# Down projection by tokens in five of eight expert passes, and an opening whose token sums run on TensorE

### Which function is being tuned?

```
x = x + 0.5 * ffn(layernorm(x))        # passes 0 to 3, one for each of 4 batches
x = x + attn(layernorm(x))             # the mixer
x = x + 0.5 * ffn(layernorm(x))        # passes 4 to 7

def ffn(h):                            # h: 4 x 1024 tokens x 128
    logits = h.mean(axis=1) @ gate_w   # one choice of experts for a whole batch
    w, i = top_k(softmax(logits), 2);  w = w / w.sum()
    return sum(w[k] * (gelu(h @ w1[i[k]] + b1[i[k]]) @ w2[i[k]] + b2[i[k]]) for k in (0, 1))
```

### What was edited?

Pass 0 takes the token-by-feature form for all eight slots; six of them ran in three products before and two in one. Its transposes back, its output copy, and its splits of hidden blocks and of the second weights are gone; GpSimd now adds its bias to x, as in passes 1 to 4. In the opening, TensorE sums the tokens with a matmul of each normalised tile against a column of ones, with one dummy matmul between tiles and nine instead of five behind the gate; ScalarE copies the turned tiles straight into `z_hi`, in two halves, and VectorE makes `z_lo` from PSUM, in two halves. The sum goes to the gate as a broadcast column, without the tile `zsum_wide`, in all passes. VectorE takes over one small step of GpSimd's in pass 0, the mixer's two powers are taken one after the other, and most places are new.

```diff
-TOKEN_PASSES = (1, 2, 3, 4)
-
-PARTS = {0: 3, 1: 0, 2: 0, 3: 0, 4: 0, 5: 3, 6: 4, 7: 4}
+TOKEN_PASSES = (0, 1, 2, 3, 4)
+
+PARTS = {0: 0, 1: 0, 2: 0, 3: 0, 4: 0, 5: 3, 6: 4, 7: 4}
...
-        "f_norm": {1: 206, 2: 366, 3: 769, 4: 1129, 5: 1489, 6: 1860, 7: 2146},
+        "f_norm": {1: 189, 2: 389, 3: 809, 4: 1149, 5: 1509, 6: 1829, 7: 2166},
...
-        "f_coef": {1: 408, 2: 704, 3: 975, 4: 1333, 5: 1623, 6: 2008, 7: 2333},
+        "f_coef": {1: 372, 2: 825, 3: 972, 4: 1360, 5: 1678, 6: 1991, 7: 2333},
...
-    WARM_EARLY, WARM = 13, 5
+    WARM_EARLY, WARM = 13, 9
     HEADS = 2
-    POOL_STEPS = 4
+    POOL_STEPS = 5
...
+            def turn_first():
+
+                act.wait_ge(f_turned_head, 1)
+                nc.scalar.activation(z_hi[:, 0, 0:HALF], aux_ps[:, 0:HALF], ACT.Copy).then_inc(zhi_head, 1)
+                act.wait_ge(f_turned, 1)
+                nc.scalar.activation(z_hi[:, 0, HALF:], aux_ps[:, HALF:], ACT.Copy).then_inc(zhi_ready, 1)
...
-                if q == 0:
-                    act.wait_ge(f_turned_head, 1)
-                    nc.scalar.activation(f_feat[:, 0:HALF], aux_ps[:, 0:HALF], ACT.Copy,
-                                         accum_out=zsum[:, 0:1]).then_inc(zt_head, 1)
-                    act.wait_ge(f_turned, 1)
-                    nc.scalar.activation(f_feat[:, HALF:], aux_ps[:, HALF:], ACT.Copy,
-                                         accum_out=zsum[:, 1:2]).then_inc(zt_ready, 1)
-                    act.wait_ge(zt_head, 1)
-                else:
-                    nc.scalar.activation(f_feat, aux_ps[:, :], ACT.Copy, accum_out=zsum[:, 0:1]).then_inc(zt_ready, 1)
-                act.wait_ge(zt_ready, q + 1)
+                nc.scalar.activation(f_feat, aux_ps[:, :], ACT.Copy, accum_out=zsum[:, 0:1]).then_inc(zt_ready, 1)
+                act.wait_ge(zt_ready, q)
...
-                chosen.extend(act.value_load(top_i[0:1, k:k + 1], min_val=0, max_val=E - 1) for k in range(TOP))
+                chosen.append(act.value_load(top_i[0:1, 0:1], min_val=0, max_val=E - 1))
...
+                chosen.append(act.value_load(top_i[0:1, 1:2], min_val=0, max_val=E - 1))
...
+                        if slot == 0 and first:
+                            pe.wait_ge(zhi_ready if h else zhi_head, 1)
+                        if slot == 0 and z is z_lo:
+                            pe.wait_ge(zlo_ready, 1 + h)
...
-                nc.tensor.matmul(aux_ps[:, 0:E], zsum_wide[:, :], gate_sb[:, :],
+                nc.tensor.matmul(aux_ps[:, 0:E], zsum[:, 0:1].broadcast_to([P, P]), gate_sb[:, :],
...
-            pre_norm(0)
+            take_aux(zlo_ready, 1, 2)
+            for t in range(NT):
+                pe.wait_ge(f_norm_done, t + 1)
+                last = nc.tensor.matmul(y_ps[:, 0:1], f_tok[:, t, :], ones[:, 0:1], start=t == 0, stop=t == NT - 1)
+                if t == NT - 1:
+                    last.then_inc(zsum_up, 1)
+                last = nc.tensor.transpose(aux_ps[:, t * P:(t + 1) * P], f_tok[:, t, :], ident[:, :])
+                if t % (NT // 2) == NT // 2 - 1:
+                    last.then_inc(f_turned_head if t < NT // 2 else f_turned, 1)
+                if t < NT - 1:
+                    nc.tensor.matmul(hid_ps[:, 0, 0:P // 2], ones[:, :], ones[:, 0:P // 2], start=True, stop=True)
             pe.wait_ge(small_in, 16)
-            pe.wait_ge(zwide_ready, 1)
-            nc.tensor.matmul(y_ps[:, HALF:HALF + E], zsum_wide[:, :], gate_sb[:, :],
+            pe.wait_ge(zsum_ready, 1)
+            nc.tensor.matmul(y_ps[:, HALF:HALF + E], zsum[:, 0:1].broadcast_to([P, P]), gate_sb[:, :],
...
+                    if q == 0:
+                        half = slice(tiles[0], tiles[-1] + 1)
+                        dve.wait_ge(f_aggr_done, half.stop)
+                        V.tensor_scalar(f_ve[:, half], f_mv[:, half, 1], LN_EPS, None, ALU.add).then_inc(f_var_eps, 1)
...
+            def split_z_first(half):
+
+                cols = slice(half * HALF, (half + 1) * HALF)
+                dve.wait_ge(zhi_ready if half else zhi_head, 1)
+                V.tensor_tensor(z_lo[:, 0, cols], aux_ps[:, cols], z_hi[:, 0, cols].bitcast(F32),
+                                ALU.subtract).then_inc(zlo_ready, 1)
...
-            def widen_sum(q):
-                dve.wait_ge(zt_ready, q + 1)
-                if q:
-                    dve.wait_ge(logits_up, q)
-                    V.tensor_scalar(zsum_wide[:, :], ones[:, :], zsum[:, 0:1], None, ALU.mult).then_inc(zwide_ready, 1)
-                else:
-                    dve.wait_ge(zt_head, 1)
-                    V.tensor_scalar(zsum_wide[:, :], ones[:, :], zsum[:, 0:1], zsum[:, 1:2],
-                                    ALU.mult, ALU.add).then_inc(zwide_ready, 1)
+            def keep_sum():
+
+                dve.wait_ge(zsum_up, 1)
+                V.tensor_copy(zsum[:, 0:1], y_ps[:, 0:1]).then_inc(zsum_ready, 1)
...
             pass_stats(0)
             pass_normalise(0)
-            widen_sum(0)
+            split_z_first(0)
+            keep_sum()
             route(0)
-            split_z(0)
+            split_z_first(1)
             split_first()
```

More of the change, by code:

```diff
@@ L43 @@
 DOWN = {False: 98, True: 132}
-TOKEN_PASSES = (1, 2, 3, 4)
-PARTS = {0: 3, 1: 0, 2: 0, 3: 0, 4: 0, 5: 3, 6: 4, 7: 4}
+TOKEN_PASSES = (0, 1, 2, 3, 4)
+PARTS = {0: 0, 1: 0, 2: 0, 3: 0, 4: 0, 5: 3, 6: 4, 7: 4}
 AT = {
     "pe": {
-        "f_norm": {1: 206, 2: 366, 3: 769, 4: 1129, 5: 1489, 6: 1860, 7: 2146},
[L52 to L59, removed]
+        "f_norm": {1: 189, 2: 389, 3: 809, 4: 1149, 5: 1509, 6: 1829, 7: 2166},
+        "f_route": {1: 249, 2: 509, 3: 949, 4: 1189, 5: 1549, 6: 1860, 7: 2186},
+        "m_norm": {0: 489, 1: 869, 2: 1229, 3: 1489},
+        "m_dt": {0: 649, 1: 1029, 2: 1349, 3: 1726},
+        "m_v": {0: 689, 1: 1069, 2: 1409, 3: 1766},
+        "m_gate": {0: 909, 1: 1269, 2: 1589, 3: 1926},
+        "m_heads": {0: 969, 1: 1309, 2: 1669, 3: 2046},
+        "m_out": {0: 989, 1: 1329, 2: 1700, 3: 2066},
+        "y_turn_y": {5: 2206, 6: 2426, 7: 2600},
@@ L60 @@
     },
     "dve": {
[L62 to L69, removed]
@@ L81 @@
[L81 to L89, removed]
@@ L90 @@
[L90 to L96, removed]
@@ L97 @@
-        "y_update": {0: 428, 1: 709, 2: 1026, 3: 1346, 4: 1720, 5: 2315, 6: 2515, 7: 2584},
+        "c_split_rest": {0: 85, 1: 115},
+        "c_proj": {0: 274},
+        "c_pre_lo": {0: 309, 1: 317, 2: 366, 3: 377, 4: 490, 5: 496, 6: 502, 7: 556},
+        "c_mixer": {0: 625},
+        "f_stats": {1: 89, 2: 193, 3: 427, 4: 1039, 5: 1392, 6: 1758, 7: 2091},
+        "f_normalise": {1: 125, 2: 279, 3: 650, 4: 1113, 5: 1493, 6: 1822, 7: 2149},
+        "f_scale_w2": {0: 248, 1: 521, 2: 862, 3: 1185, 4: 1441, 5: 1713, 6: 2054, 7: 2341},
@@ new lines @@
+        "f_split_z": {1: 260, 2: 526, 3: 990, 4: 1217, 5: 1571, 6: 1895, 7: 2261},
+        "f_route": {1: 305, 2: 595, 3: 963, 4: 1202, 5: 1568, 6: 1890, 7: 2202},
+        "f_split_w1": {1: 324},
+        "f_coef": {1: 372, 2: 825, 3: 972, 4: 1360, 5: 1678, 6: 1991, 7: 2333},
+        "f_bias": {5: 1837, 6: 2190, 7: 2383},
+        "m_stats": {0: 400, 1: 751, 2: 1057, 3: 1366},
+        "m_normalise": {0: 453, 1: 842, 2: 1146, 3: 1446},
+        "m_clip": {0: 515, 1: 891, 2: 1260, 3: 1510},
[3 rows of a table added]
+        "m_silu": {0: 611, 1: 998, 2: 1329, 3: 1658},
@@ new lines @@
+        "m_silu_lo": {0: 640, 1: 1018, 2: 1345, 3: 1698},
+        "m_decay": {0: 694, 1: 1075, 2: 1413, 3: 1779},
+        "m_dstep": {0: 737, 1: 1189, 2: 1484, 3: 1914},
+        "m_carry": {0: 778, 1: 1183, 2: 1527, 3: 1912},
+        "m_cos": {0: 779, 1: 1135, 2: 1472, 3: 1814},
+        "m_sin": {0: 802, 1: 1169, 2: 1515, 3: 1869},
+        "m_u": {0: 813, 1: 1206, 2: 1528, 3: 1926},
+        "m_u2": {0: 830, 1: 1228, 2: 1557, 3: 1960},
+        "m_scan": {0: 866, 1: 1241, 2: 1592, 3: 1971},
@@ L98 @@
+        "m_scan2": {0: 930, 1: 1266, 2: 1631, 3: 1995},
+        "m_gated": {0: 975, 1: 1322, 2: 1683, 3: 2061},
+        "m_add": {0: 1007, 1: 1337, 2: 1726, 3: 2076},
+        "s_lo": {40: 1737, 41: 1748, 42: 1806, 44: 1840, 45: 1937, 46: 1948, 48: 2046, 49: 2069, 50: 2123,
+            51: 2178, 52: 2205, 53: 2218, 54: 2278, 55: 2294, 56: 2367, 57: 2388, 58: 2420, 59: 2457, 60: 2482},
+        "y_update": {0: 384, 1: 722, 2: 1028, 3: 1352, 4: 1668, 5: 2315, 6: 2515, 7: 2584},
     },
     "act": {
-        "c_split_rest": {0: 19, 1: 100},
@@ L101 @@
[L101 to L118, removed]
@@ L119 @@
-        "y_out": {0: 356, 5: 1993, 6: 2310, 7: 2540},
+        "c_split_rest": {0: 19, 1: 60},
+        "c_pre_hi": {0: 170, 1: 180, 2: 190, 3: 300, 4: 413, 5: 448, 6: 456, 7: 464},
+        "c_proj_hi": {0: 290},
+        "f_turn": {1: 220, 2: 426, 3: 820, 4: 1140, 5: 1506, 6: 1826, 7: 2150},
+        "f_split_w1": {1: 310},
+        "f_tanh": {1: 340, 2: 746, 3: 933, 4: 1333, 5: 1616, 6: 1946, 7: 2180},
+        "f_split_w2": {5: 1660, 6: 1984, 7: 2300},
```

(101 more changed lines are left out.)

8 lines of the change are left out of this document (removed), and 6 rows, old and new, of the table AT.

### What did one profiled run look like?

One profiled execution on the slowest core, in us unless ns is written; L12 is line 12 of the kernel. 1 busy time (PEld: TensorE's weight loads), 2 busy tenths in 40 slices (PEclk: granted clock), 3 DMA queues, 4 the chain that ended last, 5 costly groups with the idle time before them and its releaser, 6 DMA issues.

```text
span 263.6 us, 4451 instructions
## 1 busy us (share of the span) xinstructions
PE 252.1 (96%) x1442; PEld 211.9 (80%) x1442; DVE 221.6 (84%) x555; ACT 204.6 (78%) x247; POOL 75.9 (29%) x84
## 2 busy tenths in 40 slices
PE   7699997999999999999999999999999999999995
PEld 6477785999979988989978999778866678887885
DVE  3668986979899998999899999899999998666632
ACT  1349899569797977877977968999989877879750
POOL 6130215550295506562015617200314004000000
PEclk9859999999999999999999999999999999999999
DMA  6589237056000061000600000600006000372022
GB/s 192 171 263 332 86 101 298 24 239 261 2 0 0 2 216 46 4 0 0 240 22 1 2 0 0 232 10 2 2 0 216 23 2 0 115 207 80 0 80 80
DMA packets 16630, 23.42 MB, mean 89 GB/s; under 512 B 1184, under 2 KB 11680, under 8 KB 16608
## 3 DMA queue, kind: packets, MB, share of 16 engines
q1 hardware_dynamic: 15296, 22.33, 25.4%
q10 hardware_dynamic: 1232, 0.55, 0.7%
q0 software_dynamic: 80, 0.26, 0.3%
HBM read 16.85 MB, written 6.29 MB: 88 GB/s over the span
## 4 chain that ended last, share of the span: by engine, by line
PE 70%; DVE 10%; issue 7%; ACT 6%; POOL 3%; DMA 1%; ACTq 1%; SPq 0%; DVEq 0%; POOLq 0%
PE hid_ps L830 27%; PE y_ps L856 18%; PE y_ps L881 12%; PE aux_ps L923 3%; PE aux_ps L970 3%; PE aux_ps L1002 2%; PE aux_ps L991 2%; POOL f_rstd L456 1%; PE aux_ps L951 1%; ACT hid L628 1%; ACT late L718 1%; DMA xt<-x_dram 1%; PE hid_ps L900 1%; DVE hid_lo L1194 1%; PE y_ps L900 1%
## 5 line engine op out<-in xcount | busy, mean ns | idle before, releaser
L830 PE MATMUL hid_ps<-z_hi,w_parts 128*128 128x512 f32 x256 | 85.4, 418 | 0.7 <-ACT w_parts L582 0.7
L628 ACT ACTIVATE hid<-hid_ps,w_sb 128x1024 f32<-128x1024 f32 x56 | 61.7, 1111 | 19.1 <-PE hid_ps L830 18.6
L856 PEld LDWEIGHTS y_ps<-w_sb,hid 128*128 128x128 f32 x512 | 61.4, 192 | 4.0 <-issue 1.2
L856 PE MATMUL y_ps<-w_sb,hid 128*128 128x128 f32 x512 | 62.6, 275 | 0.6 <-ACT hid L628 0.6
L830 PEld LDWEIGHTS hid_ps<-z_hi,w_parts 128*128 128x128 f32 x256 | 46.8, 193 | 11.6 <-issue 2.4
L830 PE MATMUL hid_ps<-z_lo,w_parts 128*128 128x512 f32 x128 | 40.9, 402 | 0.0
L1194 DVE TENSOR_TENSOR hid_lo<-hid,hid_hi 128x1024 fp32r<-128x1024 f32 x25 | 30.2, 1220 | 8.2 <-ACT hid_hi L635 8.0
L830 PEld LDWEIGHTS hid_ps<-z_lo,w_parts 128*128 128x128 f32 x128 | 24.6, 192 | 5.8
L635 ACT ACTIVATE hid_hi<-hid 128x1024 fp32r<-128x1024 f32 x25 | 26.1, 1056 | 1.5 <-PE y_ps L881 1.2
L454 POOL TENSOR_SCALAR f_ve<-f_mv 128x8 f32<-128x8 f32 (+1 forms) x9 | 4.5, 495 | 66.0 <-DVE f_mv L1067 66.0
L479 POOL TENSOR_SCALAR bias_tok<-w_sb,coef 128x128 f32<-128x128 f32 x8 | 6.2, 786 | 44.4 <-DVE coef L1163 34.1
(11 more groups left out here) (143 smaller groups left out, 463.3 us busy)
## 6 DMA issues: line engine op xcount, KB each, us to landing
w_parts<-w_split SPq DMA_DIRECT2D x12, 512.0 KB, 3.6
w_split<-mix_tmp SPq DMA_DIRECT2D x8, 512.0 KB, 2.7
w_sb<-wpack_dram SPq DMA_DIRECT2D x8, 322.5 KB, 3.8
w_sb<-wpack_dram SPq DMA_DIRECT2D x8, 258.5 KB, 3.7
late<-wpack_dram SPq DMA_DIRECT2D x2, 1024.0 KB, 7.0
xt<-x_dram SPq DMA_DIRECT2D x3, 512.0 KB, 8.6
out_dram<-xt SPq DMA_DIRECT2D x3, 512.0 KB, 3.3
rope_sb<-rope_dram SPq DMA_DIRECT2D x1, 1024.0 KB, 9.0
```

The lines of the kernel that those rows point to most:

```text
L628: nc.scalar.activation(hid[:, slot % HBUF, :], hid_ps[:, slot % 2, :], ACT.Gelu, bias=bias).then_inc(hid_ready, 1)
L830: last = nc.tensor.matmul(hid_ps[:, slot % 2, cols], w, z[:, q % 2, cols], start=first, stop=end)
L856: last = nc.tensor.matmul(y_ps[:, cols], hid[:, slot % HBUF, cols], w_sb[:, q % 2, k, W2_AT + f * P:W2_AT + (f + 1) * P], start=t == 0 and ...
```

### What were the times without the change?

| what | value |
|---|---|
| time, median of 3 runs | 264.93 us (263.94 to 265.67) |
| the profiled execution: its own time, its span | 265.42 us, 263.6 us |
| TensorE (PE) busy | 252.1 us, 96% |
| VectorE (DVE) busy | 221.6 us, 84% |
| ScalarE (ACT) busy | 204.6 us, 78% |
| GpSimd (POOL) busy | 75.9 us, 29% |
| granted TensorE clock in the first six of 40 slices, tenths | 9, 8, 5, 9, 9, 9 |
| chain that ended last: PE, DVE, issue, ACT | 70%, 10%, 7%, 6% |

### Faster or slower?

New time over old: 0.9897, so faster.

The changed kernel takes 261.81 us (261.23 to 262.38, 4 runs); the kernel before took 264.44 us (263.63 to 265.67, 4 runs). The ratio is 0.9897, with a 95% interval of 0.986 to 0.9934. The profiled executions, 265.42 us before and 262.35 us after, have spans of 263.6 and 260.6 us: 3.0 us between them, where the medians differ by 2.6. All times and traces are of fast runs, except that the profiled execution of one experiment (pass 0 in three parts again, 275.21 us) was a slow one, so that of its trace only what lies behind 125 us, at the full clock, is compared.

A forecast was written before the change was run, and what follows sets the result against it. TensorE's matrix work was taken as the bound, 96% busy over the span; savings of 1.3 + 1.4 + 0.2 + 0.5 = 3.4 us, kept as 3.2, gave 261.7 us, range 259.3 to 264.8.

The forecast's parts named there:

- an earlier start of the up projections: Opening: routing about 1.0 us earlier and 0.3 us less fetching; first up projection near 12.1 instead of 13.4, -1.3 us.
- the clock: TensorE from 13.2 to 20 us: 2.7 us lost at 0.61 of full speed, half counted as regained, -1.4 us.
- the hand-over of pass 0 to pass 1: Pass 0's down projection: six changed slots +2.3 us, output-copy wait and transposes gone -2.5 us; together about nothing, 0.2 summed.
- waits in later passes: Later passes: some 0.5 us saved from waits for the widened sum.
- the first two terms: Opening: first up projection earlier, -1.3 us, and half the clock loss from 13.2 to 20 us regained, -1.4 us.
- a risk, of some 3 us more waiting: Mixer's stretches: newly placed work makes TensorE wait some 3 us more; with half-speed clock in the opening, 266 us.
- follow the last normalised tile directly: Opening: TensorE's token sums come right after the last normalised tile, putting the routing about 1.0 us earlier.
- one expert number less to fetch: Opening, ahead of ScalarE's split of the chosen weights: fetching one number less saves some 0.3 us.
- the forecast's reason: Opening: dummy matmuls between transposes and four more behind fill gaps ahead of the clock's fall; -1.4 us counted.
- their sum of +2.3 and -2.5 us: Pass 0: six slots changing form cost +2.3 us; ScalarE's output-copy wait and the transposes going save 2.5 us.

### Why the time was forecast and its parts were not

**The time.** 261.7 us was forecast, 261.81 measured. The forecast was 3.2 us less than before, from a sum of 1.3 us for an earlier start of the up projections, 1.4 for the clock, 0.2 for the hand-over of pass 0 to pass 1, and 0.5 for waits in later passes. The medians differ by 2.6 us, the spans of the profiled pair by 3.0. In that pair the first two terms together moved the second up projection by +0.04 us, the stretch that holds the hand-over brought 0.66 (which the clock alone can explain), the later passes brought 3.14, and the end took 0.76 back. So the opening and its clock brought 2 us or more less than forecast, the later passes 2.6 more, and the hit of the total is luck.

**The main cause** of the measured gain is the new set of places. From the 27th up projection to the last (64th), the kernel before took 139.89 us and the changed one 137.48, for the same matmuls. With the changed code and the old places this stretch took 139.62 us, and 139.58 when only the later places were the old ones; with the new places and pass 0 in three parts again it took 137.44. So the places make 2.1 us of 2.4 there, and the token-by-feature form of pass 0 nothing, though with the change VectorE has 7.5 us and ScalarE 9.6 us less to do over the span. TensorE goes through the mixers and passes 2 to 7 with one wait of 0.6 us instead of six of 0.2 to 0.6; five of the six came back with the old places, and the sixth, 0.5 us for the widened sum, stayed away, as its tile is gone from the code. The forecast counted of these waits only that for the widened sum, 0.5 us, and named the new places only as a risk, of some 3 us more waiting: that term was mis-sized, at 0.5 for 3.1.

Between the 11th and the 27th up projection the gain is 0.73 us. Three variants with the same places there, with five dummies behind the gate, with none between the tiles, and with the old opening, show 0.70 to 0.73. The kernels with old places were disturbed in this stretch, so it isn't shown which part of the change makes it; the kernel before has one wait of 0.4 us there, for the mixer's rotary product.

**The step that failed: the earlier start.** The forecast had the sums "follow the last normalised tile directly", 1.0 us earlier, and left out what TensorE needs for them. The up projections were to start 1.3 us earlier and started 1.7 us later, at 15.12 instead of 13.41. VectorE normalises a tile in about 0.29 us; TensorE took 0.51 us for a tile with its sum, its transpose and its dummy. So VectorE took the sum at 10.96 us, where it had started to widen it at 10.21 before; the gate's matmul came 0.6 us later (11.27 against 10.70), and nine dummies behind it instead of five, for the most part at half clock, kept TensorE until 15.12, nearly 2 us after the split of the first weights had begun. The other 0.3 us of the step, for one expert number less to fetch, did come: from the gate's matmul to that split it was 2.35 us before and 1.90 after. Without the dummies between the tiles the sum came at 9.78 us, the first up projection at 12.30, and the kernel took 260.07 us. With the whole opening of before in the changed kernel it took 260.68 us. The new opening is no part of the gain that these runs show; by the medians it costs about 1 us as it stands.

The Trainium skill, on the page "TensorE: Matmul & The Clock Gate", section "LDWEIGHTS (loading the stationary operand)", gives the time of a weight load by its columns alone (columns / 1.2, in ns). An estimate from that page is 107 ns for a load of 128 columns, however few columns are then streamed: 0.53 us for five loads, 0.32 us for three. The trace comes near: a tile took 0.51 us where its weight-load rows count five (two for the sum, one for the transpose, two for the dummy), and 0.29 us without the dummy, with three, though there VectorE delivers a tile only every 0.29 us as well.

**The clock.** It fell in the opening after as before, and came back sooner: from 13.2 to 20 us TensorE was granted 0.88 of its speed instead of 0.61. That is 0.27 x 6.8 = 1.8 us of full-speed work, near the 1.4 forecast; with the start 1.7 us later, the second up projection stood where it had stood. But the forecast's reason, that more dummies fill the gaps ahead of the fall, is not borne out. From 10 to 20 us the grant was 0.66 before, 0.83 in the changed kernel and 0.83 as well with the whole opening of before in the changed kernel, without the dummies between the tiles and with five behind the gate. The mean grant over the span in single runs says the same: 0.986 or 0.987 in ten of fourteen runs of the kernel before that were made beside the experiments (264.89 to 266.03 us) and 0.993 or more in the other four (263.14 to 263.69), against 0.993 to 1.000 in all four runs of the changed kernel and in all four with the old opening in it. So the clock's gain comes with the rest of the change; which part of it makes it, no run tells. The kernel without dummies between the tiles kept the full clock in its profiled execution, and one with the same opening as the changed kernel kept it too and started the first up projection at 13.81 us instead of 15.12.

**The slots and the hand-over.** The prices held: a slot by tokens took 1.78 us at the end of pass 0, as the forecast took it from pass 1, against 1.39 in three parts, and the wait of 1.36 us for ScalarE's copy and the transposes behind it are gone. The stretch brought 0.66 us where 0.2 were forecast; before, its first 1.5 us still ran at half clock, which is 0.7 us by an estimate from the granted clock, so that the slots and the hand-over together brought about nothing, as their sum of +2.3 and -2.5 us says.

**What stays open.** The end takes 0.76 us back: the last stores are issued 3.2 us before the end of the span before, and 3.9 after. From the start of the last up projection's products with `z_lo` to the end it was 10.2 us before, 10.9 us or more in every kernel whose pass 0 runs by tokens, and 10.2 again with pass 0 back in three parts, so it goes with the form of pass 0. The stores from ScalarE's queue land in 2.4 us instead of 1.9 (1.9 again with pass 0 in three parts); why, no run asked. Open too is what shortens the fall of the clock, and where the 1.1 of the places' 2.1 us lies that no row shows as a wait.

### What carries over to other kernels?

When one engine is busy 96%, look for the gain in its few remaining waits and in the order of work that feeds it, and test that order apart from the code: compare the same stretch between two fixed points of the busy engine, since whole times of half-old schedules are spoilt by waits at their seams. Before a reduction is moved onto the matrix engine, count the weight loads that it adds per tile against the pace at which tiles arrive. A forecast that hits is no proof of its terms: the ledger at fixed points is what showed that two of them were wrong.
